# Non-local attention: VectorE's subtraction reads a PSUM copy of the exponentials, and the residual is added on VectorE

## The chip, the cores and the metric

The kernel runs on one core of a Trainium2 chip. The metric is the device time of one execution in microseconds (us). The engines of the core are TensorE (PE; its weight loads are PEld), VectorE (DVE), ScalarE (ACT), GpSimd (POOL) and SyncE (SP), which issues DMA transfers. Each works through its own queue in order and waits for the others at semaphores.

## What is computed

Two layers follow each other. The second (window attention, a 9x9 depthwise convolution, an MLP) is not touched. The first is a non-local block over x of shape (2, 256, 64, 64):

```python
theta = conv1x1(x, w_theta, b_theta)      # 256 -> 128 channels; phi and g likewise
L = 128 * 64                              # 8192 rows of 64
th = theta.reshape(B, L, W)
ph = swapaxes(phi.reshape(B, L, W), 1, 2)
gg = g.reshape(B, L, W)
attn = softmax(matmul(th, ph), axis=-1)   # 8192 x 8192 for each batch
o = matmul(attn, gg).reshape(B, CH, H, W)
return conv1x1(o, w_out, b_out) + x
```

The change sits in the softmax and in the last line of this block.

## The kernel before

Attention is done for each batch in 16 groups of 512 queries, and in each group in 32 units of 256 keys. Every engine has its own `group(b, g, ...)`, a loop written out over u = 0 to 31; one turn of it is called a pass here. The engines work on different units in the same pass: in pass u TensorE weighs unit u and scores unit u + 3, ScalarE takes the exponentials of unit u + 2, VectorE and GpSimd subtract for unit u + 2. The groups 1 to 13 run in a hardware loop; 0, 14 and 15 are written out.

TensorE, pass u: `pair` (L180) scores 128 queries of the next group against 1024 keys, on the high halves alone, into the two banks of `s_max`, for the row maxima; in pass 9 `project_out` (L228) projects the group before into the bank `misc`; `weigh` (L203) multiplies the probabilities of unit u, high half (L214) and low half (L216), into `acc`; in pass 28 `shift_rows` (L220) spreads the next group's negated maxima into `misc`; `score` (L195, matmuls L200 and L201) scores the two tiles of unit u + 3 into one of three banks of `sT` each, once the exponential of the tile that used the bank before has been taken (`SCORE_BANK`, `bank_before`). In the last three passes it scores the first units of the next group.

ScalarE: `exponent` (L340) takes the exponential of a scored tile (L347) from `sT` to `probs` in SBUF, in float32, four units deep. The high halves of these floats, read as bf16, are the high part of the probabilities. Besides, `copy_out` (L371) in pass 10, `stage` (L350, the next maxima's queries) in passes 20 and 29, `write_shift` (L359) in pass 28, and `copy_acc` (L364) at the end of a group.

The low part is `probs` less its high half, `p_low`. VectorE (L517) makes the first 256 of a unit's 1024 columns, GpSimd (L445) the other 768. VectorE reduces each pair of score banks to a row maximum as well (`reduce_pair`, L511; one reduction must end before TensorE's next pair), and negates the maxima in pass 27 (L529). GpSimd sums the parts of the group before in pass 1 (L455), normalises in pass 6 (L464) and adds the residual x to the projected output, one half each in passes 12 and 18 (`add_residual`, L467 to L472), from `yb`, which ScalarE's `copy_out` has filled with the projection plus bias. SP loads x (L171) and stores y (L174) for each group.

The order within an engine's queue is the order of the code; nothing is planned at run time.

Of the kernel before, what the change touches and what calls it, by code (L numbers as in the profile page):

```python
# [7 lines left out]
ALU = mybir.AluOpType  # L8
# [3 lines left out]
P = 128  # L12
# [47 lines left out]
STAGE_A = 3 * P  # L60
SCORE_BANK = [j % 3 for j in range(TILES - 1)] + [1]
# [7 lines left out]
def nonlocal_part(nc, x, wqk, bqk, wg, wout, vec, ident, x1):  # L69

    with ExitStack() as ctx:
# [31 lines left out]
        yb = sb("yb", [P, KT, QT * W])  # L103
# [40 lines left out]
        out_copied = sem("out_copied")  # L144
# [7 lines left out]
        @block.sync  # L152
        def _(sp):
            def load(b, i):

                for k in range(2):
                    sp.wait_ge(g_projected, b * CHUNKS + 2 * i + k + 1)
                    for kt in range(KT):
                        for copy in range(2):
                            sp.dma_start(x_ring[:, k, kt, :, copy], x[b, kt * P:(kt + 1) * P, bass.ts(  # L160
                                2 * i + k, CHUNK)].rearrange("p (r w) -> p r w", w=W)).then_inc(x_landed[k], 16)
            load(0, 0)
            for b in range(B):
                with sp.Fori(1, CHUNKS // 2) as i:
                    load(b, i)
                if b + 1 < B:
                    load(b + 1, 0)
                with sp.Fori(0, GROUPS) as g:

                    sp.wait_ge(y_ready, (b * GROUPS + g) * KT + 2)  # L170
                    sp.dma_start(x_res[:], x[b].rearrange("(k p) n -> p k n", p=P)[  # L171
                        :, :, bass.ts(g, QT * W)]).then_inc(res_landed, 16)
                    sp.wait_ge(y_ready, (b * GROUPS + g) * KT + 4)
                    sp.dma_start(x1[b].rearrange("(k p) n -> p k n", p=P)[:, :, bass.ts(g, QT * W)],  # L174
                                 y[:]).then_inc(y_stored, 16)
            sp.wait_ge(y_stored, 16 * (B * GROUPS + 1))

        @block.tensor
        def _(pe):
# [23 lines left out]
            def weigh(b, g, u):  # L203

                unit = (b * GROUPS + g) * UNITS + u
                for k in range(2):
                    for t in range(QT):
                        if k * GROUP + t * P == 0:
                            pe.wait_ge(low_ready_d, unit + 1)
                        elif k * GROUP + t * P == SPLIT:  # L210
                            pe.wait_ge(low_ready_p, unit + 1)
# [24 lines left out]
            def group(b, g, first, following):  # L236

                for u in range(UNITS):
# [10 lines left out]
                    if u == 28 and following >= 1:  # L249
                        pe.wait_ge(out_copied, b * GROUPS + g + 1)  # L250
                        shift_rows(b, g + 1)
# [12 lines left out]
            with pe.Fori(0, B) as b:  # L264
# [50 lines left out]
                pe.wait_ge(out_copied, b * GROUPS + 1)  # L315
# [17 lines left out]
        def _(act):  # L333
# [6 lines left out]
            def exponent(b, g, j):  # L340

                base = b * GROUPS + g
                u, k = divmod(j, 2)
                act.wait_ge(scored, base * TILES + j + 1)
                if k == 0:
                    act.wait_ge(pv_done, base * UNITS + u + 1)
                nc.scalar.activation(probs[:, u % 4, k * GROUP:(k + 1) * GROUP], sT[:, SCORE_BANK[j]],  # L347
                                     ACT.Exp).then_inc(exped, 1)
# [22 lines left out]
            def copy_out(b, g):  # L371

                act.wait_ge(out_projected, b * GROUPS + g + 2)
                act.wait_ge(y_ready, (b * GROUPS + g) * KT + 2)
                for ct in range(KT):
                    last = nc.scalar.activation(yb[:, ct], misc[:, ct * QT * W:(ct + 1) * QT * W], ACT.Identity,
                                                bias=vec_sb[:, VEC["b_out"] + ct:VEC["b_out"] + ct + 1])
                last.then_inc(out_copied, 1)

            def group(b, g, first, following):  # L380
                for u in range(UNITS):
# [6 lines left out]
                    if u == 10 and not first:  # L388
                        copy_out(b, g - 1)
# [8 lines left out]
            with act.Fori(0, B) as b:  # L398
# [26 lines left out]
                copy_out(b, GROUPS - 1)  # L425

        @block.gpsimd
        def _(pool):

            for s, n in ((qk_biased, 1), (split_done, 1), (g_ready, 1), (normed, 1), (rden_done, 1), (summed, 1),  # L430
                         (out_projected, 1), (out_copied, 1), (acc_copied, 1), (first_free, 2), (pair_free, 1),
                         (pv_done, 4), (y_ready, 2), (y_stored, 16)):
# [34 lines left out]
            def add_residual(b, g, ct):  # L467
                if ct == 0:
                    pool.wait_ge(out_copied, b * GROUPS + g + 2)
                    pool.wait_ge(res_landed, 16 * (b * GROUPS + g + 1))  # L470
                    pool.wait_ge(y_stored, 16 * (b * GROUPS + g) + 16)
                nc.gpsimd.tensor_tensor(y[:, ct], yb[:, ct], x_res[:, ct], ALU.add).then_inc(y_ready, 1)  # L472

            def group(b, g, first, following):
                for u in range(UNITS):
# [5 lines left out]
                    if not first:  # L481
# [4 lines left out]
                        if u == 12:  # L486
                            add_residual(b, g - 1, 0)
                        if u == 18:
                            add_residual(b, g - 1, 1)

            with pool.Fori(0, B) as b:
# [9 lines left out]
                add_residual(b, GROUPS - 1, 0)  # L501
                add_residual(b, GROUPS - 1, 1)

        @block.vector
        def _(dve):
# [8 lines left out]
            def low_probs(b, g, u):  # L514

                dve.wait_ge(exped, ((b * GROUPS + g) * UNITS + u) * 2 + 1)
                nc.vector.tensor_tensor(p_low[:, u % 4, 0:SPLIT], probs[:, u % 4, 0:SPLIT], p_high[:, u % 4, 0:SPLIT],  # L517
# [7 lines left out]
            def negate(b, g):  # L525
# [4 lines left out]
                                        negate=True).then_inc(neg_ready, 1)  # L530

# [6 lines left out]
            def group(b, g, first, following):  # L538
                for u in range(UNITS):
# [12 lines left out]
                    if u == 1 and not first:  # L552
                        invert(b, g - 1)

# [3 lines left out]
            with dve.Fori(0, B) as b:  # L558
# [61 lines left out]
                invert(b, GROUPS - 1)  # L620

# [943 lines left out]
```

## Time and profile before

| | |
|---|---|
| median of 3 runs | 3863.72 us (3861.15 to 3865.76) |
| profiled execution | 3863.97 us |
| its span, first to last instruction | 3862.1 us |
| TensorE (PE) busy | 3524.6 us, 91% of the span |
| VectorE (DVE) busy | 2720.6 us, 70% |
| ScalarE (ACT) busy | 1813.5 us, 47% |
| GpSimd (POOL) busy | 1752.8 us, 45% |

The shares are over the whole span. The attention fills two stretches, from about 141 to 1188 us and from 1323 to 2371 us, which are the subject here; projections come before each, and from 2380 us on the second layer runs. Busy time counts an instruction from its start to its end, so an engine that stands inside an instruction, held by something that is not a semaphore, counts as busy.

### The profile page before, as it was taken

Reading aid. Unit: us, or ns where it says so; the run is one execution under the profiler, and the core shown is the slowest. Engines: PE = TensorE matmul, PEld = TensorE weight load, DVE = VectorE, ACT = ScalarE, POOL = GpSimd, SP = SyncE. Lnnn points to the kernel's source line nnn. Section 1 sums busy time; section 2 is a strip of 40 time slices with the busy share of each in tenths; the row PEclk is TensorE's granted clock in tenths of the full one; section 3 lists DMA queues with packets and bytes.
Section 4 is the critical chain, followed back from the end, with each engine's and each line's share of the span. In section 5 each row is a group of like instructions: output and inputs, shape, how many; then the busy total and the mean of one; then the engine's idle time right before and its main releaser. Section 6 shows DMA issues by size and latency. Waiting matters only on the chain. (4 is left out here: it accounts for less than half of the span.)

```text
span 3862.1 us, 86514 instructions
## 1 busy us (share of the span) xinstructions
PE 3524.6 (91%) x31060; PEld 2100.1 (54%) x31424; DVE 2720.6 (70%) x3079; ACT 1813.5 (47%) x3182; POOL 1752.8 (45%) x1295
## 2 busy tenths in 40 slices
PE   7899999999998799999999996888885778899999
PEld 4455555555565455555555554555554778444444
DVE  6899999999986799999999995565552003222221
ACT  3455555555564355555555554444443221233332
POOL 1377777777783177777777775222221000000000
PEclk9999999999999899999999998888887899999999
DMA  3100000000001100000000004111114996000000
GB/s 84 36 7 5 11 5 11 5 11 5 11 7 47 31 7 6 10 6 5 11 5 11 5 12 81 55 42 48 48 42 109 199 208 174 27 33 33 33 27 22
DMA packets 313513, 148.36 MB, mean 38 GB/s; under 512 B 272320, under 2 KB 291392, under 8 KB 312384
## 3 DMA queue, kind: packets, MB, share of 16 engines
q1 hardware_dynamic: 306656, 121.05, 13.6%
q10 hardware_dynamic: 6752, 25.91, 2.7%
q8 instruction: 67, 1.10, 0.1%
q14 instruction: 38, 0.31, 0.0%
HBM read 113.36 MB, written 33.55 MB: 38 GB/s over the span
## 5 line engine op out<-in xcount | busy, mean ns | idle before, releaser
L445 POOL TENSOR_TENSOR p_low<-probs 128x768 bf16<-128x768 f32 x1024 | 1508.9, 1475 | 747.6 <-ACT probs L347 747.5
L347 ACT ACTIVATE probs<-sT 128x512 f32<-128x512 f32 x2048 | 1112.4, 595 | 837.8 <-PE sT L201 836.4
L511 DVE TENSOR_REDUCE chunk_max<-s_max 128x1 f32<-128x1024 f32 x960 | 1164.3, 1213 | 44.1 <-PE s_max L191 39.7
L517 DVE TENSOR_TENSOR p_low<-probs 128x256 bf16<-128x256 f32 x1024 | 981.4, 958 | 32.6 <-ACT probs L347 30.8
L214 PE MATMUL acc<-g_sb,probs 128*128 128x129 bf16 x8192 | 866.7, 222 | 5.8 <-POOL p_low L445 5.8
L214 PEld LDWEIGHTS acc<-g_sb,probs 128*128 128x128 bf16 x8192 | 717.4, 97 | 226.0 <-issue 203.4
L216 PE MATMUL acc<-g_sb,p_low 128*128 128x65 bf16 x8192 | 828.8, 193 | 0.0
L201 PE MATMUL sT<-q,kl 128*128 (+1 forms) x2048 | 778.2, 380 | 19.0 <-issue 0.4
L216 PEld LDWEIGHTS acc<-g_sb,p_low 128*128 128x128 bf16 x8192 | 730.8, 98 | 11.3
L200 PE MATMUL sT<-q,kh 128*128 (+1 forms) x1698 | 646.3, 381 | 0.3
L191 PE MATMUL s_max<-kh,qm_staged 64*128 64x512 bf16 x1920 | 376.0, 388 | 16.8 <-DVE chunk_max L511 6.2
L191 PEld LDWEIGHTS s_max<-kh,qm_staged 64*128 64x128 bf16 x1920 | 92.0, 93 | 435.6 <-DVE chunk_max L511 409.4
L1169 PE MATMUL conv<-conv_v_ch,band 128*64 128x128 f32 x2560 | 200.0, 280 | 79.8 <-DMA band<-in_taps 44.9
L200 PEld LDWEIGHTS sT<-q,kh 128*128 128x128 bf16 x2048 | 200.0, 98 | 125.9 <-issue 2.8
L201 PEld LDWEIGHTS sT<-q,kl 128*128 128x128 bf16 x2048 | 201.0, 98 | 121.6 <-issue 1.4
L788 POOL TENSOR_TENSOR window_att<-window_att,window_amax 128x512 f32<-128x512 f32 x64 | 66.7, 1042 | 421.8 <-DVE window_amax L1035 420.6
L1169 PEld LDWEIGHTS conv<-conv_v_ch,band 128*64 128x64 f32 x2560 | 195.6, 138 | 84.2 <-issue 84.0
L1366 PE MATMUL mlp_ob<-mlp_hid,fc2w_sb 128*128 128x512 f32 x512 | 235.4, 592 | 0.0
L1179 DVE COPY gz<-conv 128x512 f32 x32 | 22.1, 691 | 262.3 <-PE conv L1169 262.3
L1149 ACT ACTIVATE conv_v_ch<-conv_v_sb 128x576 f32 x64 | 73.5, 1198 | 194.0 <-PE conv L1169 163.7
L1366 PEld LDWEIGHTS mlp_ob<-mlp_hid,fc2w_sb 128*128 128x128 f32 x512 | 97.3, 190 | 122.5 <-issue 118.9
L820 PE MATMUL window_pj<-window_xn,window_qkvw_sb 128*128 128x512 f32 x128 | 102.4, 974 | 52.8 <-ACT window_xn L922 52.8
(106 smaller groups left out, 3285.7 us busy)
## 6 DMA issues: line engine op xcount, KB each, us to landing
band<-in_taps SPq DMA_DIRECT2D x128, 320.0 KB, 6.0
x_ring<-in_x SPq DMA_DIRECT2D x64, 256.0 KB, 3.8
conv_v_sb<-v_scratch ACTq DMA_DIRECT2D x16, 1024.0 KB, 18.7
x_res<-in_x SPq DMA_DIRECT2D x32, 256.0 KB, 2.8
x_scratch<-y SPq DMA_DIRECT2D x32, 256.0 KB, 2.2
window_x_in<-x_scratch SPq DMA_DIRECT2D x16, 512.0 KB, 3.8
v_scratch<-window_vt SPq DMA_DIRECT2D x512, 16.0 KB
o_scratch<-window_o_sb ACTq DMA_DIRECT2D x16, 512.0 KB, 2.9
```

Of the source, the lines that this page charges most:

```text
L191: last = nc.tensor.matmul(s_max[:, half], qm[rows, t * P:(t + 1) * P], kh[rows, (c + half) * 512:(c + half + 1) * 512], start=True, stop=True)
L200: nc.tensor.matmul(sT[:, SCORE_BANK[j]], kh[:, ks], q1[:, qs], start=True, stop=False)
L201: nc.tensor.matmul(sT[:, SCORE_BANK[j]], kl[:, ks], q2[:, qs], start=False, stop=True).then_inc(scored, 1)
L214: nc.tensor.matmul(out, p_high[:, u % 4, cols], g_sb[:, 2 * u + k, :], start=u == 0 and k == 0 and t % 2 == 0, stop=False, skip_group_chec ...
L216: last = nc.tensor.matmul(out[:, 0:W + 1], p_low[:, u % 4, cols], g_sb[:, 2 * u + k, 0:W + 1], start=False, stop=False, skip_group_check=True)
L347: nc.scalar.activation(probs[:, u % 4, k * GROUP:(k + 1) * GROUP], sT[:, SCORE_BANK[j]], ACT.Exp).then_inc(exped, 1)
L445: nc.gpsimd.tensor_tensor(p_low[:, u % 4, SPLIT:], probs[:, u % 4, SPLIT:], p_high[:, u % 4, SPLIT:], ALU.subtract).then_inc(low_ready_p, 1)
L511: nc.vector.tensor_reduce(chunk_max[:, p:p + 1], s_max[:].rearrange("p h n -> p (h n)"), X, ALU.max).then_inc(pair_free, 1)
L517: nc.vector.tensor_tensor(p_low[:, u % 4, 0:SPLIT], probs[:, u % 4, 0:SPLIT], p_high[:, u % 4, 0:SPLIT], ALU.subtract).then_inc(low_ready_ ...
L820: last = nc.tensor.matmul(bank[:], qkvw_sb[:, kt, col:col + P], xn[:, kt], start=kt == 0, stop=kt == KT - 1)
L1169: last = nc.tensor.matmul(conv[s % 2][64 * kt:64 * kt + 64, c], band[:, s, kt, c, e], v_ch[:, s % 2, kt, c, :, 2 * e:2 * e + W], start=e = ...
L1366: last = nc.tensor.matmul(ob[ct][:], fc2w_sb[:, ft, ct * P:(ct + 1) * P], hid[:, ft], start=ft == 0, stop=ft == FT - 1)
```

## The change

In units whose number is not in the new tuple `NO_COPY`, ScalarE takes the exponential of a unit's first 256 columns twice: once into the PSUM bank `misc`, then, as before, with the rest into `probs`. VectorE's subtraction reads its first operand from `misc` in these units, and from `probs` in the others. There is one copy at a time: before it writes a copy ScalarE waits until VectorE has done the subtraction of the unit before. The units left out are those in which `misc` holds the projected output (9 to 13) or the shift (29 to 31). ScalarE's `copy_out`, the tile `yb` and GpSimd's `add_residual` go; VectorE's new `residual` adds bias and x to the projection straight from `misc` in pass 10. `y_ready` counts once per group now, and it takes the place of `out_copied` in TensorE's waits. The diff, cut to its core:

```diff
+NO_COPY = (9, 10, 11, 12, 13, 29, 30, 31)
...
-                    sp.wait_ge(y_ready, (b * GROUPS + g) * KT + 2)
+                    sp.wait_ge(y_ready, b * GROUPS + g + 1)
                     sp.dma_start(x_res[:], x[b].rearrange("(k p) n -> p k n", p=P)[
                         :, :, bass.ts(g, QT * W)]).then_inc(res_landed, 16)
-                    sp.wait_ge(y_ready, (b * GROUPS + g) * KT + 4)
+                    sp.wait_ge(y_ready, b * GROUPS + g + 2)
...
                         if k * GROUP + t * P == 0:
-                            pe.wait_ge(low_ready_d, unit + 1)
+                            pe.wait_ge(low_ready_d, unit + 2)
...
                     if u == 28 and following >= 1:
-                        pe.wait_ge(out_copied, b * GROUPS + g + 1)
+                        pe.wait_ge(y_ready, b * GROUPS + g + 1)
                         shift_rows(b, g + 1)
...
             def exponent(b, g, j):
...
                 if k == 0:
                     act.wait_ge(pv_done, base * UNITS + u + 1)
+                if k == 0 and u not in NO_COPY:
+
+                    act.wait_ge(low_ready_d, base * UNITS + u + 1)
+                    if u == NO_COPY[4] + 1:
+                        act.wait_ge(y_ready, base + 1)
+                    if u == 0:
+                        act.wait_ge(shift_ready, base + 1)
+                    nc.scalar.activation(misc[:, 0:SPLIT], sT[:, SCORE_BANK[j], 0:SPLIT], ACT.Exp)
                 nc.scalar.activation(probs[:, u % 4, k * GROUP:(k + 1) * GROUP], sT[:, SCORE_BANK[j]],
                                      ACT.Exp).then_inc(exped, 1)
...
-            def copy_out(b, g):
-
-                act.wait_ge(out_projected, b * GROUPS + g + 2)
-                act.wait_ge(y_ready, (b * GROUPS + g) * KT + 2)
-                for ct in range(KT):
-                    last = nc.scalar.activation(yb[:, ct], misc[:, ct * QT * W:(ct + 1) * QT * W], ACT.Identity,
...
-                    if u == 10 and not first:
-                        copy_out(b, g - 1)
...
-            def add_residual(b, g, ct):
-                if ct == 0:
-                    pool.wait_ge(out_copied, b * GROUPS + g + 2)
-                    pool.wait_ge(res_landed, 16 * (b * GROUPS + g + 1))
-                    pool.wait_ge(y_stored, 16 * (b * GROUPS + g) + 16)
-                nc.gpsimd.tensor_tensor(y[:, ct], yb[:, ct], x_res[:, ct], ALU.add).then_inc(y_ready, 1)
...
-                        if u == 12:
-                            add_residual(b, g - 1, 0)
-                        if u == 18:
-                            add_residual(b, g - 1, 1)
...
         def _(dve):
...
             def low_probs(b, g, u):
...
-                nc.vector.tensor_tensor(p_low[:, u % 4, 0:SPLIT], probs[:, u % 4, 0:SPLIT], p_high[:, u % 4, 0:SPLIT],
+                whole = probs[:, u % 4, 0:SPLIT] if u in NO_COPY else misc[:, 0:SPLIT]
+                nc.vector.tensor_tensor(p_low[:, u % 4, 0:SPLIT], whole, p_high[:, u % 4, 0:SPLIT],
                                         ALU.subtract).then_inc(low_ready_d, 1)
...
+            def residual(b, g):
+                dve.wait_ge(out_projected, b * GROUPS + g + 2)
+                dve.wait_ge(res_landed, 16 * (b * GROUPS + g + 1))
+                dve.wait_ge(y_stored, 16 * (b * GROUPS + g) + 16)
+                for ct in range(KT):
+                    last = nc.vector.scalar_tensor_tensor(
+                        y[:, ct], misc[:, ct * QT * W:(ct + 1) * QT * W],
+                        vec_sb[:, VEC["b_out"] + ct:VEC["b_out"] + ct + 1], x_res[:, ct], ALU.add, ALU.add)
+                last.then_inc(y_ready, 1)
...
                     if u == 1 and not first:
                         invert(b, g - 1)
+                    if u == 10 and not first:
+                        residual(b, g - 1)
```

## Rows read from the trace of the kernel before

**Rows 1.** The page: its first line, and each engine's busy time and share.

```profile
span 3862.1 us, 86514 instructions
PE 3524.6 (91%) x31060; PEld 2100.1 (54%) x31424; DVE 2720.6 (70%) x3079; ACT 1813.5 (47%) x3182; POOL 1752.8 (45%) x1295
```

**Rows 2.** The page's costliest groups, ScalarE's: busy us, mean ns | idle before.

```profile
L347 ACT ACTIVATE probs<-sT 128x512 f32<-128x512 f32 x2048 | 1112.4, 595 | 837.8 <-PE sT L201 836.4
```

**Rows 3.** Timeline, weight loads, a plain pass: start us, us, instruction, [idle before <-releaser].

```profile
557.99 0.10 PEld L191 LDWEIGHTS s_max<-kh,qm_staged 64*128 64x128 bf16 x2 [0.42 <-DVE chunk_max L511]
...
559.25 0.10 PEld L200 LDWEIGHTS sT<-q,kh 128*128 128x128 bf16 x1
...
559.98 0.10 PEld L191 LDWEIGHTS s_max<-kh,qm_staged 64*128 64x128 bf16 x2 [0.42 <-DVE chunk_max L511]
```

**Rows 4.** Timeline, VectorE, the same plain pass.

```profile
558.59 1.21 DVE L511 TENSOR_REDUCE chunk_max<-s_max 128x1 f32<-128x1024 f32 x1
559.72 0.93 DVE L517 TENSOR_TENSOR p_low<-probs 128x256 bf16<-128x256 f32 x1
560.58 1.21 DVE L511 TENSOR_REDUCE chunk_max<-s_max 128x1 f32<-128x1024 f32 x1
```

**Rows 5.** Timeline, ScalarE and GpSimd, around the same plain pass.

```profile
557.75 1.09 ACT L347 ACTIVATE probs<-sT 128x512 f32<-128x512 f32 x2 [0.91 <-PE sT L201]
...
558.91 1.47 POOL L445 TENSOR_TENSOR p_low<-probs 128x768 bf16<-128x768 f32 x1 [0.53 <-ACT probs L347]
```

**Rows 6.** Single VectorE lines over the whole span: duration ns min/median/max.

```profile
L517 DVE TENSOR_TENSOR p_low<-probs x1024: 408/936/1614, 148.1 to 2367.3; 128x256 bf16<-128x256 f32 x171
...
L573 DVE TENSOR_TENSOR proj<-sT,bqk_sb x64: 671/690/693, 16.8 to 1309.4; 128x512 f32<-128x512 f32 x64
...
L1452 DVE SCALAR_TENSOR_TENSOR mlp_x<-mlp_pj,vec_sb,mlp_x_in x32: 741/746/751, 3296.7 to 3803.4; 128x512 f32<-128x512 f32 x32
```

**Rows 7.** Timeline, weight loads and VectorE, pass 10 of the same group.

```profile
566.97 0.10 PEld L191 LDWEIGHTS s_max<-kh,qm_staged 64*128 64x128 bf16 x2 [0.42 <-issue]
...
568.22 0.10 PEld L200 LDWEIGHTS sT<-q,kh 128*128 128x128 bf16 x1
568.96 0.10 PEld L191 LDWEIGHTS s_max<-kh,qm_staged 64*128 64x128 bf16 x2 [0.42 <-DVE chunk_max L511]
...
567.40 1.22 DVE L511 TENSOR_REDUCE chunk_max<-s_max 128x1 f32<-128x1024 f32 x1 [0.76 <-PE s_max L191]
568.54 1.09 DVE L517 TENSOR_TENSOR p_low<-probs 128x256 bf16<-128x256 f32 x1
```

**Rows 8.** Timeline, pairs behind GpSimd's residual and behind the negation.

```profile
577.09 0.10 PEld L191 LDWEIGHTS s_max<-kh,qm_staged 64*128 64x128 bf16 x2 [0.59 <-DVE chunk_max L511]
...
602.10 1.23 DVE L511 TENSOR_REDUCE chunk_max<-s_max 128x1 f32<-128x1024 f32 x1 [0.16 <-DVE neg_max L529]
...
603.38 0.10 PEld L191 LDWEIGHTS s_max<-kh,qm_staged 64*128 64x128 bf16 x2 [0.64 <-DVE chunk_max L511]
```

**Rows 9.** Timeline, VectorE and weight loads, the end of the group.

```profile
607.18 1.30 DVE L517 TENSOR_TENSOR p_low<-probs 128x256 bf16<-128x256 f32 x1
...
608.84 0.10 PEld L200 LDWEIGHTS sT<-q,kh 128*128 128x128 bf16 x1
609.67 0.10 PEld L191 LDWEIGHTS s_max<-kh,qm_staged 64*128 64x128 bf16 x2 [0.51 <-DVE chunk_max L511]
```

**Rows 10.** Timeline, a weight load in the last group of batch 1.

```profile
1160.53 0.10 PEld L214 LDWEIGHTS acc<-g_sb,probs 128*128 128x128 bf16 x1 [0.86 <-POOL p_low L445]
```

**Rows 11.** Timeline, ScalarE and GpSimd, the end of batch 2.

```profile
2374.38 0.84 ACT L376 ACTIVATE yb<-misc,vec_sb 128x256 f32<-128x256 f32 x2 [2.77 <-PE misc L232]
...
2375.46 1.40 POOL L472 TENSOR_TENSOR y<-yb,x_res 128x256 f32<-128x256 f32 x2 [2.38 <-ACT yb L376]
```

**Rows 12.** Timeline, ScalarE and VectorE, the start of batch 1.

```profile
145.92 1.08 ACT L347 ACTIVATE probs<-sT 128x512 f32<-128x512 f32 x2 [0.61 <-PE sT L201]
...
148.11 0.71 DVE L517 TENSOR_TENSOR p_low<-probs 128x256 bf16<-128x256 f32 x1
```

More of the change, by code:

```diff
@@ L102, in nonlocal_part @@
         x_res = sb("x_res", [P, KT, QT * W])
-        yb = sb("yb", [P, KT, QT * W])
         y = sb("y", [P, KT, QT * W])
@@ L143, in nonlocal_part @@
         out_projected = sem("out_projected")
-        out_copied = sem("out_copied")
         res_landed = sem("res_landed")
@@ L313, in _ @@
                 pe.wait_ge(g_ready, (b + 1) * CHUNKS + 1)
-                pe.wait_ge(out_copied, b * GROUPS + 1)
+                pe.wait_ge(y_ready, b * GROUPS + 1)
                 shift_rows(b, 0)
@@ L369, in copy_acc @@
                 nc.scalar.activation(accs[:], acc[:, :, 0:2 * VX], ACT.Identity).then_inc(acc_copied, 1)
-            def copy_out(b, g):
-                act.wait_ge(out_projected, b * GROUPS + g + 2)
-                act.wait_ge(y_ready, (b * GROUPS + g) * KT + 2)
-                for ct in range(KT):
-                    last = nc.scalar.activation(yb[:, ct], misc[:, ct * QT * W:(ct + 1) * QT * W], ACT.Identity,
-                                                bias=vec_sb[:, VEC["b_out"] + ct:VEC["b_out"] + ct + 1])
-                last.then_inc(out_copied, 1)
             def group(b, g, first, following):
@@ L424, in _ @@
                 group(b, GROUPS - 1, False, 0)
-                copy_out(b, GROUPS - 1)
         @block.gpsimd
@@ L430, in _ @@
             for s, n in ((qk_biased, 1), (split_done, 1), (g_ready, 1), (normed, 1), (rden_done, 1), (summed, 1),
-                         (out_projected, 1), (out_copied, 1), (acc_copied, 1), (first_free, 2), (pair_free, 1),
-                         (pv_done, 4), (y_ready, 2), (y_stored, 16)):
+                         (out_projected, 1), (acc_copied, 1), (first_free, 2), (pair_free, 1),
+                         (pv_done, 4), (low_ready_d, 1), (y_ready, 1), (y_stored, 16)):
                 pool.sem_inc(s, n)
@@ L500, in _ @@
                 normalise(b, GROUPS - 1)
-                add_residual(b, GROUPS - 1, 0)
-                add_residual(b, GROUPS - 1, 1)
         @block.vector
@@ L620, in _ @@
                 invert(b, GROUPS - 1)
+                residual(b, GROUPS - 1)
 def load_band(engine, taps, band, band_landed, n, s):
```

## The prediction

> **What bounds the kernel now.** I read the busy shares first, then one plain pass of the attention loop on each engine, then the passes that last longer. Attention is 1024 passes of `group` (2 batches x 16 groups x 32 units), and TensorE is the busiest engine of the page [rows 1]. Shares don't decide here, because VectorE has no idle time in the loop either. The pass does. I count time in a pass from the weight load of its row-maximum pair (L191), t = 0. In the plain pass of [rows 3] the second score loads at 1.26 us and the next pair at 1.99, 0.73 behind it. That gap is TensorE's own queue, and no other engine makes it: after the output projection, where VectorE's reduction had ended early, at 568.62 (567.40 + 1.22), the pair still came at 568.96, 0.74 behind its score load at 568.22 [rows 7]. So a plain pass is bound by TensorE at 1.99 us, and a faster VectorE cannot shorten it.
>
> VectorE is full in the same pass for another reason [rows 4, 5]: reduction at 558.59, subtraction at 559.72, next reduction at 560.58, 1.99 us apart. The subtraction has a median of 936 ns and a minimum of 408 [rows 6]; the one at 559.72 ends at 560.65, 0.27 behind the end of GpSimd's own subtraction (558.91 + 1.47 = 560.38). It waits for GpSimd, then runs. The reduction behind it must end 0.05 ahead of the next pair (602.10 + 1.23 = 603.33, pair at 603.38, [rows 8]), at 1.94 in the pass; it starts at 0.60 (558.59 - 557.99), takes 1.21 and ends at 1.81. VectorE has 0.13 us to spare per pass, no more.
>
> What can be won are the passes in which TensorE does wait. Their pair loads show more idle time than the plain 0.42 of [rows 3]: 0.59 behind each of GpSimd's two residual halves (+0.17, twice per group; one is shown), 0.64 behind the negation (+0.22) [rows 8], and 0.51 behind the sum of parts and again at the group's end (+0.09 each; the second is shown, [rows 9]). That is 0.74 us per group, 19.2 over the 26 groups that have all five. A batch's fifteenth group lacks the end (0.43), its first has the negation alone (0.22): 1.3 more, 20.5 us in all. In the last group, without pairs, TensorE waits 0.86 us behind a residual half of GpSimd [rows 10], twice per batch: 3.4 us.
>
> **The change, part by part.**
>
> **The copy and the subtraction.** In 24 of 32 units ScalarE runs one more exponential of 256 columns into the PSUM bank `misc`, and VectorE subtracts from there. The subtraction: a VectorE operation on one PSUM and one SBUF input takes 690 ns at 512 columns [rows 6], less 256 columns at the reduction's rate (1.21 us for 1024, so at most 0.30; I take 0.27): 0.42 us, against 0.41 uncontended today. What the row that ends at 560.65 shows is a subtraction with two SBUF inputs, held until GpSimd ends. The Trainium skill (SBUF — State Buffer, section "Who interferes with whom") says that a VectorE instruction with two SBUF inputs contends with a GpSimd instruction that reads SBUF, and that one with a single SBUF input does not; the first half agrees with the trace, no run yet shows the second for a subtraction, and without it the time would be rival 3's. The copy: two exponentials of 512 take 1.09 us together and one 0.595 [rows 2, 5], so they start 0.49 apart and 256 columns occupy 0.28; the dearer bound is the two output copies, 0.84 for two [rows 11], which at 0.48 each start 0.36 apart. No row shows ScalarE writing PSUM. I take 0.28, as it is an exponential from the same bank; 0.21, the bare columns, is the floor.
>
> The copy adds a wait: `low_ready_d`, the subtraction of the unit before. Behind it in ScalarE's queue stand the unit's two exponentials and everything after; GpSimd's subtraction and the scores' banks wait for those. In a copied pass: reduction at 0.43, its earliest (567.40 - 566.97, [rows 7]); subtraction 1.14 later at 1.57, done at 1.99; hand-over 0.06 (0.07 from ScalarE's 558.84 to GpSimd's 558.91 in [rows 5]); copy at 2.05; first exponential from 2.33 to 2.93. Today it starts at 1.75 (557.75 less 556.00). Its bank is wanted by the second score of the next pass, whose load comes at 1.99 + 1.26 = 3.25, so with 0.05 of hand-over 0.27 us are left: copied passes stay at 1.99 and cost nothing. VectorE has half a microsecond free in each, which hides the negation, the sum of parts and what GpSimd did to it: the 20.5 us go.
>
> **The end of a group.** Units 29 to 31 are not copied, unit 0 of the next group is. Its copy waits for the subtraction of unit 31, which is the old, contended one and comes late: 607.18 to 608.48 [rows 9]. Nothing ahead of it changes, as the shift's rows and the staging copies keep their place. So: copy at 608.54, first exponential from 608.82 to 609.42, hand-over 0.05. The second score of the next pass wants that bank (`bank_before(3)` is tile 0); it loads at 608.84 today and at 609.47 then, 0.63 late. So it goes in the 28 groups whose end has reductions (0 to 13 of each batch): +17.6 us. With the dearer copy it is 0.71.
>
> **The residual.** Two operations on VectorE in pass 10, behind the subtraction of unit 12, which is not copied. Price: 746 ns for 512 columns [rows 6], less 0.27, is 0.48, and the second starts 0.40 behind the first. Its waits (projection of pass 9, x loaded and y stored long before) are fulfilled; behind it stands the next reduction, and behind that TensorE's pair. Unit 12's subtraction ends at 569.63 [rows 7], so the two run from 569.55 to 570.43, the reduction from 570.35 to 571.56, and the pair of pass 12 loads at 571.61 in place of 568.96 + 1.99 = 570.95: 0.66 late. Unit 14, the first copied one again, waits for a late subtraction: 0.04 more by the steps above. 0.70 in 28 groups (1 to 14 of each batch): +19.6 us. If each takes only what a subtraction takes, it is 0.6.
>
> **What is removed and moved.** ScalarE's two output copies lay in its idle time (0.91 us per pass, [rows 5]): nothing. GpSimd's halves are counted above. SP loads x and stores y on a count that comes eight passes earlier; nothing in the loop waits for either. TensorE's shift, in pass 28, waits for `y_ready` of pass 10: nothing. At the end of batch 2, ScalarE's first copy begins at 2374.38 and GpSimd ends at 2376.86 [rows 11], 2.48 us; VectorE takes 0.88: -1.6 us. In batch 1 the next projection doesn't wait for y: 0.
>
> **The start of a batch.** ScalarE does unit 1 at 145.92; its copy must now wait for unit 0's subtraction, which stands behind three reductions and starts at 148.11 [rows 12]. So it starts at 148.6, 2.7 us later, ahead of the third unit's scores and the pairs behind them. Some of that hides behind the reductions that the first pass waits for anyway: between 0 and 2.7, I take 1.7: +3.4 us for two batches.
>
> **Sum.** -20.5 - 3.4 + 17.6 + 19.6 - 1.6 + 3.4 = +15.1 us on the span of 3862.1 [rows 1]: 3877.2. The profiled run took 3863.97, 1.9 above its span and 0.25 above the median: 3879.1 us. The staging copies ahead of unit 23 may add 0.1 per group; with the bounds of copy, residual and start the forecast reaches from 3873 to 3890.
>
> **Rivals.**
>
> 1. Faster: the port. Both new stalls need a subtraction that GpSimd holds up. If, with the residual gone from it, GpSimd came to units 12 and 31 later than VectorE does (568.54 in [rows 7], 607.18 in [rows 9]), VectorE would go first: unit 12 would end 0.7 earlier and the residual fit in, unit 31 end at 607.60 and the next exponential at 608.54, ahead of 608.84. Both stalls vanish: 3879.1 - 37.2 = 3841.9. Against it: the exponentials of both units are not copied and come as early as today. 0.12.
> 2. Only one of the two stalls is real, because a bank or the reduction has slack that I overlook: 3859.5 or 3861.5, no change by the 0.2% (7.7 us) that a measurement of this kernel can tell. 0.16.
> 3. The change doesn't do what it says: the subtraction from PSUM still waits for GpSimd. Each copied pass then hands over 0.67 later than I count, 0.40 beyond the slack: 24 x 30 x 0.40 = 288 us, some 4170. Against it: the reductions read PSUM beside a busy GpSimd and always take 1.21 to 1.23. 0.03.
> 4. Slower still: copy, PSUM write and hand-over together take over 0.27 more than I count. Each 0.1 us beyond is paid in 24 x 30 passes, 72 us: 3900 to 3960. For it: no row shows such a write; against it: the dear bound adds 0.08. 0.11.
>
> My forecast has 0.58. **Range:** 3856 to 3920 takes in rival 2, the forecast's bounds and the beginning of rival 4, and leaves out some 0.2; the forecast's own is 3873 to 3890. Faster 0.12 (rival 1), same 0.16 (rival 2), slower 0.72 (forecast, 3 and 4).
>
> **What would show it.** Right: subtractions from `misc` of 0.42 beside a busy GpSimd; copied passes at 1.99; pair loads with 0.42 idle behind the negation and where GpSimd's residual was; a pair 0.66 late two passes behind the residual; a second-score load that waits 0.6 for ScalarE at each group's end. Wrong: copied passes above 2.0 us (rivals 3, 4), or no late pair in pass 12 (rivals 1, 2).

## The result and the profile after

The changed kernel takes 3884.64 us, the median of five runs (3879.83 to 3888.87), against 3863.72 for five runs of the kernel before beside it (3859.39 to 3869.98): 1.0055 times as long, interval 1.0044 to 1.0067. That is 20.9 us slower; the forecast was 15.4 us slower.

The first line of the page after and its row of busy shares, to be held against [rows 1]:

```profile
span 3882.7 us, 87982 instructions
...
PE 3519.7 (91%) x31060; PEld 2096.5 (54%) x31424; DVE 2391.4 (62%) x3143; ACT 2004.2 (52%) x3886; POOL 1686.2 (43%) x1231
```

VectorE lost 329 us of busy time and the kernel became slower. TensorE's work is the same 31060 matmuls. What grew is its waiting, and the shares don't say where.

The page's costliest groups, those of the changed operations (busy us, mean ns of one | idle before, releaser):

```profile
L199 PEld LDWEIGHTS sT<-q,kh 128*128 128x128 bf16 x2048 | 200.0, 98 | 157.3 <-ACT probs L354 44.5
...
L353 ACT ACTIVATE misc<-sT 128x256 f32<-128x256 f32 x768 | 282.5, 368 | 488.4 <-PE sT L200 366.9
...
L500 DVE TENSOR_TENSOR p_low<-misc,probs 128x256 bf16<-128x256 f32 x768 | 318.9, 415 | 54.8 <-ACT probs L354 54.8
L500 DVE TENSOR_TENSOR p_low<-probs 128x256 bf16<-128x256 f32 x256 | 248.3, 970 | 11.5 <-ACT probs L354 11.5
```

768 subtractions now read `misc` and take 415 ns each. The 256 uncopied ones take 970 on average, against 958 before. The score loads (line 200 before, 199 after) now wait for ScalarE's exponentials (44.5 us).

**A plain copied pass.** Timeline of VectorE, GpSimd, ScalarE and the weight loads, after, in the same group that [rows 3 to 5] show of before (start us, duration, instruction, [idle before <- releaser]):

```profile
590.11 0.41 DVE L500 TENSOR_TENSOR p_low<-misc,probs 128x256 bf16<-128x256 f32 x1
...
590.07 1.47 POOL L440 TENSOR_TENSOR p_low<-probs 128x768 bf16<-128x768 f32 x1 [0.52 <-ACT probs L354]
...
590.62 0.37 ACT L353 ACTIVATE misc<-sT 128x256 f32<-128x256 f32 x1 [0.63 <-PE sT L200]
590.90 1.08 ACT L354 ACTIVATE probs<-sT 128x512 f32<-128x512 f32 x2
...
588.54 0.10 PEld L190 LDWEIGHTS s_max<-kh,qm_staged 64*128 64x128 bf16 x2 [0.42 <-DVE chunk_max L493]
...
589.80 0.10 PEld L199 LDWEIGHTS sT<-q,kh 128*128 128x128 bf16 x1
590.01 0.10 PEld L200 LDWEIGHTS sT<-q,kl 128*128 128x128 bf16 x1
590.53 0.10 PEld L190 LDWEIGHTS s_max<-kh,qm_staged 64*128 64x128 bf16 x2 [0.42 <-DVE chunk_max L493]
```

GpSimd works from 590.07 to 591.54; the subtraction runs inside that time, at once and in 0.41 us. So do 614 of the 768 copied ones, and none of the 768 takes more than 0.43. The Trainium skill (SBUF — State Buffer, section "Who interferes with whom") says that a VectorE instruction with at most one SBUF input, outside the two-port modes, does not contend with GpSimd, and that one with two contends with a GpSimd instruction that reads SBUF. The trace agrees on both sides: 415 ns on average with one SBUF input, 970 with two. The copy starts 0.28 us ahead of the exponential, and the pair comes every 1.99. Everything that the change set out to do in this pass, it does.

**Where the time went.** I took the weight load of each unit's first P·V matmul (line 214 before, 213 after) and compared the intervals between them. A group that has all the stalls takes 65.71 us before and 66.62 after: +0.91, in each of the 26 groups. Every interval but these is the same within 0.01:

| in each group | predicted, us | measured, us |
|---|---|---|
| stalls behind the negation, the sum of parts and GpSimd's two halves | -0.65 | -0.64 |
| residual: pair two passes behind it | +0.66, and 0.04 at unit 14 | +0.65, and 0 at unit 14 |
| end of group (0.63 late, less the 0.09 that was there) | +0.54 | +0.46 |
| pass 9 | 0 | +0.44 |
| sum | +0.59 | +0.91 |

The residual, on VectorE and in the weight loads, after:

```profile
577.51 1.09 DVE L500 TENSOR_TENSOR p_low<-probs 128x256 bf16<-128x256 f32 x1
578.52 0.86 DVE L520 SCALAR_TENSOR_TENSOR y<-misc,vec_sb,x_res 128x256 f32<-128x256 f32 x2
579.30 1.21 DVE L493 TENSOR_REDUCE chunk_max<-s_max 128x1 f32<-128x1024 f32 x1
...
577.92 0.10 PEld L190 LDWEIGHTS s_max<-kh,qm_staged 64*128 64x128 bf16 x2 [0.42 <-DVE chunk_max L493]
580.57 0.10 PEld L190 LDWEIGHTS s_max<-kh,qm_staged 64*128 64x128 bf16 x2 [1.08 <-DVE chunk_max L493]
```

The two operations take 0.86, the reduction starts 0.78 later than it would have, and the pair comes 2.65 us behind the last one: 0.66 late, as worked out.

The end of the group, where [rows 9] show the kernel before:

```profile
616.25 1.30 DVE L500 TENSOR_TENSOR p_low<-probs 128x256 bf16<-128x256 f32 x1
...
617.63 0.37 ACT L353 ACTIVATE misc<-sT 128x256 f32<-128x256 f32 x1 [1.40 <-DVE p_low L500]
618.01 1.09 ACT L354 ACTIVATE probs<-sT 128x512 f32<-128x512 f32 x2
...
616.66 0.10 PEld L190 LDWEIGHTS s_max<-kh,qm_staged 64*128 64x128 bf16 x2 [0.42 <-DVE chunk_max L493]
...
618.66 0.10 PEld L199 LDWEIGHTS sT<-q,kh 128*128 128x128 bf16 x1 [0.87 <-ACT probs L354]
618.68 0.10 PEld L200 LDWEIGHTS sT<-q,kl 128*128 128x128 bf16 x1
619.20 0.10 PEld L190 LDWEIGHTS s_max<-kh,qm_staged 64*128 64x128 bf16 x2 [0.42 <-issue]
```

The chain is the one that was written down: late subtraction (ends 617.55), copy, exponential, second score load. It loads 2.00 behind its pair in place of 1.26, 0.74 late. That is more than the 0.63 predicted because the copy holds ScalarE's queue for 0.38 here (617.63 to 618.01), and not for the 0.28 of a plain pass; it does so at all 30 group ends. But the next pair is 0.54 behind it, not the 0.73 of a plain pass: TensorE's queue has run dry, and the load of line 200 follows after 0.02 us (0.21 in the plain pass, 589.80 and 590.01), with the pair 0.52 behind that in both. So 0.74 of lateness at the load is 0.55 at the pair.

**The part that was not foreseen: pass 9.** After:

```profile
569.48 0.61 POOL L459 TENSOR_TENSOR o_grp<-o_sum,rden 128x256 f32<-128x256 f32 x1
570.05 1.47 POOL L440 TENSOR_TENSOR p_low<-probs 128x768 bf16<-128x768 f32 x1
...
570.09 1.71 DVE L500 TENSOR_TENSOR p_low<-probs 128x256 bf16<-128x256 f32 x1
571.73 1.21 DVE L493 TENSOR_REDUCE chunk_max<-s_max 128x1 f32<-128x1024 f32 x1
...
570.51 0.10 PEld L190 LDWEIGHTS s_max<-kh,qm_staged 64*128 64x128 bf16 x2 [0.42 <-DVE chunk_max L493]
572.99 0.10 PEld L190 LDWEIGHTS s_max<-kh,qm_staged 64*128 64x128 bf16 x2 [0.90 <-DVE chunk_max L493]
```

And the same place in the kernel before:

```profile
560.34 0.79 POOL L464 TENSOR_TENSOR o_grp<-o_sum,rden 128x256 f32<-128x256 f32 x1
561.09 1.46 POOL L445 TENSOR_TENSOR p_low<-probs 128x768 bf16<-128x768 f32 x1
...
561.72 1.12 DVE L517 TENSOR_TENSOR p_low<-probs 128x256 bf16<-128x256 f32 x1
...
561.98 0.10 PEld L191 LDWEIGHTS s_max<-kh,qm_staged 64*128 64x128 bf16 x2 [0.42 <-DVE chunk_max L511]
564.02 0.10 PEld L191 LDWEIGHTS s_max<-kh,qm_staged 64*128 64x128 bf16 x2 [0.47 <-DVE chunk_max L511]
```

Unit 9 is the first uncopied unit behind copied ones. Its subtraction is issued at 570.09, 0.04 us after GpSimd began its own, and stands through all of that: 571.80 is 570.05 + 1.47 + 0.28. This is no single case: all 228 uncopied subtractions of this kernel that begin while GpSimd is inside an instruction end 0.28 us behind that instruction, and the other 28 take 0.41; in the kernel before, 1020 of 1024 end 0.28 or 0.29 behind it. In the kernel before, VectorE came 0.63 us into GpSimd's instruction and so waited 0.6 less. Counted from the pair, GpSimd now begins 0.43 later (0.46 ahead of it in place of 0.89) and VectorE 0.16 earlier (0.42 ahead in place of 0.26). The next reduction ends at 572.94 and the pair loads at 572.99, 2.48 behind the last one; before, it was 2.04. GpSimd is that late for two reasons, both visible: the copies put ScalarE's exponentials 0.6 later in the pass (first exponential 0.37 behind the pair, 590.90 against 590.53; before 0.24 ahead of it, 557.75 against 557.99 in [rows 3, 5]), and the normalisation (line 464 before, 459 after) stands right ahead of this subtraction.

**Outside the plain groups.** In the last group of each batch the time from the first unit's P·V loads to the last's fell from 50.76 us to 48.11: 5.3 us in both, against 3.4 predicted. The first weight load of batch 1's P·V came 3.1 us later, that of batch 2 at an unchanged distance from batch 1's last: 3.1 against 3.4. Behind attention the profiled run was 4.2 us shorter, 1.6 of it foreseen: in place of [rows 11] VectorE's two operations stand there, 0.88 us from 2399.72, as predicted.

The rest of that stretch differs by up to 10.9 us among the kernels below (1486.7 to 1497.6 us from the last unit's P·V to the end), whose code there is the same but for the last residual, so I read nothing into it. This is also why the experiments are read by intervals first and by medians second.

### The profile page after: what moved, and what is told of

Same layout as the page of the kernel before. It is cut to its first block and busy times, and to the rows that moved or that the text cites. A ratio compares the mean times of both kernels' runs of the same rounds, so it can differ in the third digit from the quotient of the medians.

```text
span 3882.7 us, 87982 instructions
## 1 busy us (share of the span) xinstructions
PE 3519.7 (91%) x31060; PEld 2096.5 (54%) x31424; DVE 2391.4 (62%) x3143; ACT 2004.2 (52%) x3886; POOL 1686.2 (43%) x1231
## 3 DMA queue, kind: packets, MB, share of 16 engines
q1 hardware_dynamic: 306656, 121.05, 13.5%
## 5 line engine op out<-in xcount | busy, mean ns | idle before, releaser
L353 ACT ACTIVATE misc<-sT 128x256 f32<-128x256 f32 x768 | 282.5, 368 | 488.4 <-PE sT L200 366.9
L500 DVE TENSOR_TENSOR p_low<-misc,probs 128x256 bf16<-128x256 f32 x768 | 318.9, 415 | 54.8 <-ACT probs L354 54.8
L199 PEld LDWEIGHTS sT<-q,kh 128*128 128x128 bf16 x2048 | 200.0, 98 | 157.3 <-ACT probs L354 44.5
L500 DVE TENSOR_TENSOR p_low<-probs 128x256 bf16<-128x256 f32 x256 | 248.3, 970 | 11.5 <-ACT probs L354 11.5
```

The source lines that it names most:

```text
L199: nc.tensor.matmul(sT[:, SCORE_BANK[j]], kh[:, ks], q1[:, qs], start=True, stop=False)
L353: nc.scalar.activation(misc[:, 0:SPLIT], sT[:, SCORE_BANK[j], 0:SPLIT], ACT.Exp)
L500: nc.vector.tensor_tensor(p_low[:, u % 4, 0:SPLIT], whole, p_high[:, u % 4, 0:SPLIT], ALU.subtract).then_inc(low_ready_d, 1)
```

## The experiments

Eight kernels, on two chips in groups of four, each beside runs of the kernel before: 3861.64 us on the first chip (residual alone, residual in pass 9, exponential first, normalisation earlier), 3859.92 on the second. Differences are against these. My theory for the part that was missed: VectorE and GpSimd cannot run a two-input subtraction at the same time (I call what they share the port), at unit 9 VectorE comes a few hundredths of a microsecond after GpSimd, and that costs 0.44 us per group. The rival: pass 9, with its projection, is simply longer with copied units ahead of it.

**Each half of the change alone.** The residual on VectorE with no unit copied:

```diff
-NO_COPY = (9, 10, 11, 12, 13, 29, 30, 31)
+NO_COPY = (0, 1, 2, 3, 4, 5, 6, 7, 8, 9, 10, 11, 12, 13, 14, 15, 16, 17, 18, 19, 20, 21, 22, 23, 24, 25, 26, 27, 28, 29, 30, 31)
...
-                    if u == NO_COPY[4] + 1:
+                    if u == 99:
```

> The second half of the change alone: no unit is copied, residual on VectorE in pass 10. Theory: GpSimd's two waits of 0.17 go and a pair 0.66 late comes in pass 12, +0.33 us in 28 groups or +9; minus 3.4 in the last groups and 1.6 at the end: 3863.7 + 4 = about 3868 us. Rival (the copies are the whole cost): 3858 or less. Rival (the residual is the whole cost): 3884.

Measured: 3866.63 us, 5.0 slower than before, ratio 1.0012 (1.0002 to 1.0021). The same pair is late by the same amount:

```profile
569.61 0.10 PEld L190 LDWEIGHTS s_max<-kh,qm_staged 64*128 64x128 bf16 x2 [0.42 <-DVE chunk_max L493]
...
572.26 0.10 PEld L190 LDWEIGHTS s_max<-kh,qm_staged 64*128 64x128 bf16 x2 [1.08 <-DVE chunk_max L493]
```

2.65 again, +0.65 per group, less the 0.34 of GpSimd's two halves: a group of 66.03, +0.32, and nothing else changed in it. The last groups give back 1.38 each. Pass 9 is 2.80 as before, so the residual has no part in its stall.

The copies alone, with ScalarE's output copies and GpSimd's residual as they were:

```diff
+                if k == 0 and u not in NO_COPY:
+
+                    act.wait_ge(low_ready_d, base * UNITS + u + 1)
+                    if u == NO_COPY[4] + 1:
+                        act.wait_ge(out_copied, base + 1)
...
+                    nc.scalar.activation(misc[:, 0:SPLIT], sT[:, SCORE_BANK[j], 0:SPLIT], ACT.Exp)
...
+                whole = probs[:, u % 4, 0:SPLIT] if u in NO_COPY else misc[:, 0:SPLIT]
+                nc.vector.tensor_tensor(p_low[:, u % 4, 0:SPLIT], whole, p_high[:, u % 4, 0:SPLIT],
```

> The first half of the change alone: copies and subtractions from the bank, residual still by ScalarE and GpSimd. Theory: 0.44 late in pass 9, 0.55 at the group's end and, as no late pair hides it, some 0.4 at unit 14, whose copy waits for an old-style subtraction; less 0.6 for the waits behind the negation, the sum of parts and GpSimd's residual: +0.8 us in 28 groups, +22, and +4 at the batches' starts: about 3888 us, so that the halves do not add up (the residual's stall and unit 14's lie over each other). Rival (the residual is the whole cost): 3864 or less.

Measured: 3876.42 us, 16.5 slower, ratio 1.0047 (1.0029 to 1.0064), some 12 us below what was expected: 5 us of this are the group's end and unit 14, priced at 0.55 and 0.4 and measured at 0.46 and 0.31, and 4.8 the last groups, which give back 2.38 each and were left out. GpSimd's residual halves cost nothing in this kernel: they lie in copied passes, where VectorE doesn't need the port, and the intervals of 2.16 are 1.99 there. What it does pay is unit 14, the first copied unit behind uncopied ones:

```profile
577.52 0.10 PEld L192 LDWEIGHTS s_max<-kh,qm_staged 64*128 64x128 bf16 x2 [0.42 <-DVE chunk_max L520]
...
579.28 0.10 PEld L201 LDWEIGHTS sT<-q,kh 128*128 128x128 bf16 x1 [0.62 <-ACT probs L356]
...
579.82 0.10 PEld L192 LDWEIGHTS s_max<-kh,qm_staged 64*128 64x128 bf16 x2 [0.42 <-DVE chunk_max L520]
```

The second score load waits 0.62 for ScalarE, whose copy stands behind unit 13's contended subtraction; the pair at 579.82 is 2.30 behind the last, 0.31 late. Pass 9 shows its +0.44 and the end of the group its +0.46. So the copies bring the pass 9 stall, and the residual brings its own. The two kernels add up to the whole, 5.0 and 16.5 against 20.9, but only because two things cancel: GpSimd's 0.34 is taken away in both, and the 0.31 at unit 14 shows only where the residual doesn't delay the pass before it (+0.32 + 0.57 + 0.34 - 0.31 = 0.92 against 0.91).

**Pass 9, in three ways.** First, GpSimd's normalisation one unit earlier:

```diff
-                        if u == 6:
+                        if u == 5:
                             normalise(b, g - 1)
```

> The changed kernel with one edit: GpSimd normalises in pass 5 in place of 6. Theory: the 0.44 us of pass 9 come from GpSimd's subtraction of unit 9 starting 0.04 us before VectorE reaches its own, because the normalisation has made it late; with the normalisation a pass earlier that subtraction starts half a microsecond earlier and VectorE loses less: the pair of pass 9 is on time within 0.05. 28 x 0.43 = 12 us: about 3872 us. Rival (the projection waits for the normalised group or for the copies' bank): no change or worse.

Measured: 3871.87 us, 10.2 slower than before, ratio 1.003 (1.0018 to 1.0041).

```profile
568.18 1.14 DVE L500 TENSOR_TENSOR p_low<-probs 128x256 bf16<-128x256 f32 x1
...
566.15 2.89 POOL L440 TENSOR_TENSOR p_low<-probs 128x768 bf16<-128x768 f32 x2
...
570.60 0.10 PEld L190 LDWEIGHTS s_max<-kh,qm_staged 64*128 64x128 bf16 x2 [0.42 <-DVE chunk_max L493]
```

Unit 9's subtraction still waits for GpSimd, but GpSimd ends at 569.04, and 569.04 + 0.28 = 569.32 is in time. The pair at 570.60 is 2.00 behind the last (568.60); a group takes 66.15, 0.47 less than in the changed kernel.

Second, units 9 and 10 copied too, so that VectorE needs no port there. The projection then has to wait for the subtraction of unit 10, as both use `misc`:

```diff
-NO_COPY = (9, 10, 11, 12, 13, 29, 30, 31)
+NO_COPY = (11, 12, 13, 29, 30, 31)
...
+                        pe.wait_ge(low_ready_d, (b * GROUPS + g) * UNITS + 10 + 2)
...
-                    if u == NO_COPY[4] + 1:
+                    if u == 14:
```

> The changed kernel with units 9 and 10 copied as well; TensorE waits for unit 10's subtraction before it projects into the bank. Theory: the subtraction of unit 9 no longer needs GpSimd's port, so the 0.44 us of pass 9 go and nothing else changes: 28 x 0.44 = 12 us, about 3872. Rival (the bank's handing over to the projection costs as much): 3884.

Measured: 3873.46 us, 13.5 slower than before, ratio 1.0032 (1.0021 to 1.0043): by the intervals the same as the last one. The group is 66.15 again, and the added wait costs nothing.

```profile
568.07 0.41 DVE L501 TENSOR_TENSOR p_low<-misc,probs 128x256 bf16<-128x256 f32 x1
```

Third, without being made for it, the kernel that does the copy twice. It has a second exponential of the same 256 columns, into a spare SBUF tile, between the copy and the unit's exponentials; its purpose was to measure what the copy costs and what slack it has:

```diff
                     nc.scalar.activation(misc[:, 0:SPLIT], sT[:, SCORE_BANK[j], 0:SPLIT], ACT.Exp)
+                    nc.scalar.activation(spare[:], sT[:, SCORE_BANK[j], 0:SPLIT], ACT.Exp)
```

> The changed kernel with the suspected cost doubled: of each copied unit ScalarE takes one more exponential of the same 256 columns, into a spare SBUF tile that nobody reads, between the copy and the unit's own exponentials. Theory: a copied pass has 0.25 us to spare between the first exponential and the second score of the next pass; 0.28 more leaves it short by 0.03 to 0.05 in some 700 passes (20 to 35 us), and the ends of the groups and the units behind uncopied ones pay the 0.28 in full (8 to 16 us): 3915 to 3935. Rival (ScalarE's added time is paid in every pass): 700 x 0.28 = 200 us more, about 4085. Rival (there is far more to spare): 3895.

Measured: 3908.18 us, 48.3 slower than before, ratio 1.0126 (1.011 to 1.0141), below what was expected. The second score load of a plain copied pass, and unit 9:

```profile
590.86 0.10 PEld L200 LDWEIGHTS sT<-q,kh 128*128 128x128 bf16 x1 [0.16 <-ACT probs L356]
...
573.41 0.56 DVE L502 TENSOR_TENSOR p_low<-probs 128x256 bf16<-128x256 f32 x1
...
573.08 0.61 POOL L461 TENSOR_TENSOR o_grp<-o_sum,rden 128x256 f32<-128x256 f32 x1
573.65 4.68 POOL L442 TENSOR_TENSOR p_low<-probs 128x768 bf16<-128x768 f32 x3
```

With 0.28 us more on ScalarE the second score load of a plain pass begins to wait for ScalarE. It comes 1.29 behind its pair (589.57) in place of 1.26, and the pair still comes every 1.99: 0.25 of the 0.28 was slack at the load, near the 0.27 of the prediction, and the 0.03 beyond it costs nothing, as 0.19 of a load's lateness cost nothing at the group's end. So the 20 to 35 us that were expected from these passes did not come. Had the 0.28 been paid in every copied pass, it would have been 24 x 30 x 0.28 = 202 us. It is paid where ScalarE's queue is longer: +0.39 behind the staging copies, +0.27 at the end of the group, +0.18 at unit 14, and 3.2 us in each last group. And pass 9 got faster by 0.49, on a slower ScalarE: GpSimd is now late enough that VectorE comes 0.33 into the normalisation, not behind the start of the subtraction. It is held until 0.28 behind the normalisation's end (573.08 + 0.61 + 0.28 = 573.97) and goes ahead of GpSimd's subtraction (from 573.65), so that its own takes 0.56 in place of 1.71. That decides for the race: nothing else in pass 9 was eased. Its profiled run stands 20.8 us above that of the changed kernel, as the intervals do. By medians, each against the kernel before beside it, it is 27; of the 6.5 us between, 3.8 is what those two medians of the kernel before differ by (3863.72 and 3859.92), and 2.8 is that the profiled execution was the fastest of its four.

**The end of the group.** The first exponential of the unit goes ahead of the copy, so that the bank of tile 0 doesn't wait for the late subtraction of unit 31:

```diff
+                last = nc.scalar.activation(probs[:, u % 4, k * GROUP:(k + 1) * GROUP], sT[:, SCORE_BANK[j]], ACT.Exp)
                 if k == 0 and u not in NO_COPY:
...
-                    nc.scalar.activation(misc[:, 0:SPLIT], sT[:, SCORE_BANK[j], 0:SPLIT], ACT.Exp)
-                nc.scalar.activation(probs[:, u % 4, k * GROUP:(k + 1) * GROUP], sT[:, SCORE_BANK[j]],
-                                     ACT.Exp).then_inc(exped, 1)
+                    last = nc.scalar.activation(misc[:, 0:SPLIT], sT[:, SCORE_BANK[j], 0:SPLIT], ACT.Exp)
+                last.then_inc(exped, 1)
```

> The changed kernel with one edit: of a copied unit ScalarE takes the first tile's exponential into SBUF first and the copy second. Theory: the copy's wait no longer holds that exponential up, so that the 0.55 us at each group's end shrink to about 0.12 (the bank is free when the copy has read it), and GpSimd starts 0.28 earlier in copied passes, so that the wait of pass 9 shrinks from 0.44 to about 0.23. 28 x 0.64 = 18 us and 3 us at the batches' starts: about 3864 us; the 0.65 of pass 12 stays. Rival (the extra ScalarE work itself costs, wherever it stands): no change, 3884.

Measured: 3859.25 us, 2.4 faster than before, ratio 0.9996 (0.9986 to 1.0006), no difference that can be told. This one edit takes back all that was lost, 5 us more than expected.

```profile
563.81 1.40 DVE L500 TENSOR_TENSOR p_low<-probs 128x256 bf16<-128x256 f32 x1
...
563.46 1.47 POOL L440 TENSOR_TENSOR p_low<-probs 128x768 bf16<-128x768 f32 x1
...
564.23 0.10 PEld L190 LDWEIGHTS s_max<-kh,qm_staged 64*128 64x128 bf16 x2 [0.42 <-DVE chunk_max L493]
...
566.40 0.10 PEld L190 LDWEIGHTS s_max<-kh,qm_staged 64*128 64x128 bf16 x2 [0.59 <-DVE chunk_max L493]
```

The group's end takes 2.08 again, 0.46 less, and pass 9 gives back another 0.32: GpSimd gets its data earlier and starts 0.35 ahead of VectorE (563.46 against 563.81), so that the pair is 2.17 behind the last, 0.18 late and not 0.49. This edit was not made for pass 9, and still moved it as the race has it.

**The residual's place.** One pass earlier, in pass 9, whose projection leaves VectorE idle time behind the subtraction:

```diff
-                    if u == 10 and not first:
+                    if u == 9 and not first:
                         residual(b, g - 1)
```

> The changed kernel with one edit: VectorE's residual in pass 9 in place of 10, where VectorE stands idle for 1.2 us while TensorE projects. Theory (three places, each its own wait): the pair of pass 12 is no longer 0.65 late. But unit 14's copy now waits for an old-style subtraction of unit 13 that nothing makes early, so that the second score of pass 12 comes some 0.4 late, as at a group's end: net -0.25 us in 28 groups, about 3877 us. Rival (the residual is the whole cost): 3884.6 - 18 = 3866 or less. Rival (VectorE has no room anywhere): no change, 3884.

Measured: 3877.2 us, 15.6 slower than before, ratio 1.0038 (1.0026 to 1.0051).

```profile
573.86 0.86 DVE L520 SCALAR_TENSOR_TENSOR y<-misc,vec_sb,x_res 128x256 f32<-128x256 f32 x2
575.13 1.23 DVE L493 TENSOR_REDUCE chunk_max<-s_max 128x1 f32<-128x1024 f32 x1 [0.41 <-PE s_max L190]
...
580.44 0.10 PEld L199 LDWEIGHTS sT<-q,kh 128*128 128x128 bf16 x1 [0.62 <-ACT probs L354]
```

The residual is now free, as VectorE is idle for 0.41 behind it. But of the 0.65 only 0.34 comes back (a group of 66.28): unit 14's copy waits for the late subtraction of unit 13, as in the kernel with the copies alone, and takes 0.31.

**All of it together.** The residual in pass 9, the exponential first, and copies in all units but 11 and 29 to 31 (so that unit 9 needs no port, and the first copied unit behind an uncopied one is 12), with the projection's wait and the order of the exponentials from the two kernels above:

```diff
-NO_COPY = (9, 10, 11, 12, 13, 29, 30, 31)
+NO_COPY = (11, 29, 30, 31)
...
-                    if u == NO_COPY[4] + 1:
+                    if u == 12:
...
-                    if u == 10 and not first:
+                    if u == 9 and not first:
```

> All three remedies in one kernel: residual in pass 9, the exponential ahead of the copy, and every unit copied but 11 and 29 to 31. Theory: of the 1.64 us per group that the change added 0.12 at the group's end stay; 28 x 1.5 = 42 us and 3 at the starts off the changed kernel: about 3839 us, 25 faster than the kernel before, which is what its own waits were worth. Rival (some of it comes back as a wait not seen so far, as at units 11 or 12): 3845 to 3860.

Measured: 3840.22 us, 19.7 faster than before, ratio 0.9946 (0.9934 to 0.9957); it beats both kernels. The one place where a pair is still late:

```profile
608.32 0.10 PEld L190 LDWEIGHTS s_max<-kh,qm_staged 64*128 64x128 bf16 x2 [0.60 <-DVE chunk_max L494]
```

A group takes 65.12 against 65.71, the last group 48.08 against 50.76. What is left is 0.17 at the group's end, where the late subtraction still reaches the pair through the reduction.

## Why the prediction came out as it did

- **The sign and most of the size.** The forecast of 3879.1 (own range 3873 to 3890) was 5.5 us below the 3884.6 measured. That two new stalls per group would cost more than the old ones gave back was right, and each stands at the place and in the chain that was named.
- **Copy and subtraction.** Subtraction 0.42 predicted, 0.41 to 0.43 measured; copy 0.28 in ScalarE's queue, 0.28 measured in 708 of 768; copied pass 1.99, measured 1.99; slack 0.27, and by the doubled copy 0.25. Rivals 3 and 4 fall with this, and rival 2 as both stalls are there. No row of the kernel before showed these two operations; the nearest rows sufficed.
- **Stalls that go.** All did, 0.64 of the 0.65 in the table above; the negation's pair, for one, has 0.42 idle again (it was 0.64, [rows 8]).
- **The residual.** Predicted 0.66, measured 0.66. The 0.04 added for unit 14 was wrong in this kernel (0) and far too small elsewhere (0.31): the late pair gives ScalarE time there, and where it isn't late, the wait is the end-of-group chain over again. Rival 1 needed VectorE to come ahead of GpSimd at units 12 and 31, and it does not: 1.09 and 1.30 before and after [rows 7, 9].
- **The end of the group.** The chain was right. The load was 0.74 late, more than the 0.63, as the copy occupied 0.38 there (the dearer bound, 0.36, was the nearer one), but the pair was 0.55 late. The step that put the load's lateness down as the pair's was wrong: in a plain pass a load runs ahead of its matmul, and 0.19 of its lateness costs nothing. The step came out 0.08 per group too dear.
- **What failed: "cost nothing" in the step "copied passes stay at 1.99 and cost nothing".** They do stay at 1.99; what they cost falls on the pass behind them. The step worked out that copies put the exponentials later, 1.75 to 2.33 in the pass, and asked only which bank that delays. GpSimd takes its data from the same exponentials. It was followed into units 12 and 31, and not into unit 9, where GpSimd, with a normalisation to do, begins 0.43 later in the pass than before, and VectorE 0.16 earlier. That is 0.44 x 28 = 12.3 us, missing from the sum.
- **The last groups.** -3.4 predicted, -5.3 measured. The step counted the waits behind GpSimd's residual only. GpSimd is the bound of that group: its own subtractions had been stretched by VectorE's, and became shorter. Taking its residual away gives back only 1.38 per group (the residual alone), 2.8 of the 3.4; there its subtractions still take 1631 ns, and 1506 with the copies alone. From the operations of the last group of batch 1, before and after (grouped by line: busy us, mean ns | idle before):

```profile
L445 POOL TENSOR_TENSOR p_low<-probs 128x768 bf16<-128x768 f32 x31 | 49.3, 1620 | 0.0
```

```profile
L440 POOL TENSOR_TENSOR p_low<-probs 128x768 bf16<-128x768 f32 x31 | 46.3, 1507 | 2.2 <-ACT probs L354 0.9
```

- **The sum.** The missing 12.3, less 3.4 of steps that were too dear (0.08 and 0.04 in 28 groups), 1.9 in the last groups and 2.9 outside the groups, is 4.1 of the 5.5. The rest is in the first and the fifteenth group of each batch, whose seams I had not worked out singly (+0.22 at unit 14 of the first and +0.25 at the end of the fifteenth, for instance). So the working was off by more than the result shows: 12.3 us of missing cost are offset by 8.2 of costs put too high and savings put too low, 2.6 of them behind attention, where the kernels differ by up to 10.9. That the time fell inside the forecast's own range is in part luck.

## What to carry to other kernels

When a change shifts one engine in time and not another, go through the places where the shifted and the unshifted passes meet: every stall that the copies brought (units 9, 14 and 0) is at such a seam, and none inside the passes that the change was made for. The residual's stall is of the plain kind: 0.86 us more in a queue that had 0.13 to spare. A wait that is added to a queue belongs behind whatever in that queue others are waiting for; here, one exponential moved ahead of the waiting copy was worth the whole loss. And two engines that share a port are worth an order in the schedule: in pass 9, coming 0.04 us behind GpSimd cost VectorE almost the whole of GpSimd's instruction.

## What the hardware showed that was not expected

- A two-input subtraction of VectorE that begins during a GpSimd instruction waits for the rest of it and ends 0.28 us behind it, at whatever point it came, in all 228 cases of the changed kernel: 570.05 + 1.47 + 0.28 = 571.80 when VectorE came 0.04 later than GpSimd; 563.46 + 1.47 + 0.28 = 565.21 when it came 0.35 later; 0.27 in [rows 4, 5]. Where it met the normalisation in place of the subtraction behind it, it took 0.56 (573.08 + 0.61 + 0.28 = 573.97), ahead of that subtraction.
- GpSimd pays too, where its instructions follow each other: the 31 subtractions of a last group took 1620 ns each with VectorE's two-input subtractions beside them and 1507 with most of these gone; the normalisation took 0.79 in the kernel before and 0.61 after, in 30 of 32 groups each.
- An exponential from one PSUM bank into another, 256 columns, lasts 0.37 us, with the next one 0.28 behind its start in 708 of 768 cases, and 0.37 to 0.38 in 58, at the ends of groups and at unit 23, behind the staging copies.
- A slower ScalarE made one pass of the loop faster by 0.49 us, by letting VectorE go ahead of GpSimd's subtraction.
